# Gated recurrence on eight cores: the three loads of w issued from ScalarE's DMA queue

## The chip, the cores and the metric

The kernel runs on the 8 cores of one Trainium2 chip. Each core computes a part of the batch of its own, and no core waits for another. Each core has a TensorE (PE), a VectorE (DVE), a ScalarE (ACT), a GpSimd (POOL) and a SyncE (SP), and 16 DMA engines that move data from device memory to the core's SBUF and back. The time is device microseconds of the slowest core. Before, it was 163.9 us (median of 3 runs).

## What is computed

A gated recurrent layer over x (128 sequences, 64 steps, 256 features), conditioned on a second input, and added to x:

```
vz = video @ C_z + b_z;  vr = video @ C_r + b_r;  vh = video @ C + b
xz, xr, xh = x @ W_z, x @ W_r, x @ W           # for all steps
for each step t:
    z  = sigmoid(xz[t] + h @ U_z + vz)
    r  = sigmoid(xr[t] + h @ U_r + vr)
    hh = tanh(xh[t] + (r * h) @ U + vh)
    h  = (1 - z) * h + z * hh
    out[t] = x[t] + h
```

There are three gates, R, Z and H, and each has a matrix of every kind: u (times the state), w (times x) and c (times the condition, `cond` in the code).

## The kernel before

Each core takes 16 sequences and holds everything in SBUF: features lie on the 128 partitions, in two halves. The 64 steps form four chunks of 16. For each chunk and gate one PSUM bank (`pre`) holds the sums; a bank is first seeded with v (the c product plus bias, scaled), then the products of x with w are added for the whole chunk, and then each step adds its products with u. Every matrix is split into a high and a low part (`u_hi`, `u_lo`, `w_hi`, `w_lo`, the same for x), so a product is made of several matmuls. The scale of the parts is found on the chip from the largest entries of u (`u_max`, then a small matmul that brings the bound to all partitions, L323, then `exponent` and `scales`).

The engines have programs of their own and wait for each other by semaphores; each engine runs its instructions strictly in the order of the code.

SyncE (L222 to L239) issues all loads, in this order: u for R, Z and H (L225), `small` (condition and bias, L226), c for Z and H (L228), chunk 0 of x (L229), c for R (L230), w for Z, H and R (L232), and chunks 1 to 3 of x (L234). Each load of u, c, w or x is 256 KB, `small` is 19 KB. Then SyncE waits for results and stores them.

ScalarE (from L389) begins with the load of its function table (L411), then waits for the scales, makes `u_hi` for Z (L414), then `x_hi` of chunk 0 (`take_x_hi`, L394, when chunk 0 has landed), seeds a bank (`seed`, L402), makes `w_hi` for H (`high_of_w`, L408), seeds, makes `w_hi` for R and seeds the last bank. After that it runs the gates of the steps.

VectorE reduces each u as it lands (L476), computes the scales, makes `u_hi` and `u_lo` for R, then v for Z and H (L496, L500), `w_hi` for Z (L463), v for R and the low parts.

TensorE's order at the start: 12 matmuls on zeros that mark the banks and keep it busy (L300), the bound (L321, L323; the second waits for the three reductions), the products with c for Z and H (`times_c`, L308, each waits for its load of c), one matmul on zeros, the products with c for R (L308), two more on zeros (L300), and then the products of chunk 0 with w, 36 matmuls in the order Z, H, R (`project`, L291). Step 0 follows, and in the later steps the products of the next chunk with w are put between those with u.

Of the kernel before, what the change touches and what calls it, by code (L numbers as in the profile page):

```python
# [58 lines left out]

def gated_recurrence(nc, x, small, u_all, w_all, c_all, out):  # L60
    _, T, _, B = x.shape
    E = NC * P
    CHUNKS = T // CHUNK
    assert CHUNKS * CHUNK == T and CHUNK * NC * B * 4 == 2048 and u_all.shape == (P, 3, NC, E)

    with ExitStack() as ctx:
        def sb(name, shape, dt=F32):
            return ctx.enter_context(nc.sbuf_tensor(name, shape, dt))
# [4 lines left out]
        def sem(name):  # L73
            return ctx.enter_context(nc.semaphore(name))


        w_raw = sb("w_raw", [P, 3, NC, E])
# [55 lines left out]
        def sums(t, g):  # L133
            return pre[t // CHUNK % 2][g][:, t % CHUNK]
# [13 lines left out]
        def chunk_of(tensor, c):  # L148
            return tensor[:, c * CHUNK:(c + 1) * CHUNK]

        def scale_of(what, g):
            return scales[:, what, g:g + 1].bitcast(F32)
# [3 lines left out]
        w_loaded = [sem(f"w_loaded{g}") for g in range(3)]  # L156
# [38 lines left out]
        SEEDING = (Z, H, R)  # L195
# [26 lines left out]
        @block.sync  # L222
        def _(sp):
            for g in (R, Z, H):
                sp.dma_start(u_raw[:, g], u_all[:, g]).then_inc(u_loaded[g], 16)  # L225
            sp.dma_start(small_sb[:], small).then_inc(small_loaded, 16)  # L226
            for g in (Z, H):
                sp.dma_start(c_raw[:, g], c_all[:, g]).then_inc(c_loaded[g], 16)  # L228
            sp.dma_start(chunk_of(x_sb, 0), chunk_of(x, 0)).then_inc(x_loaded[0], 16)  # L229
            sp.dma_start(c_raw[:, R], c_all[:, R]).then_inc(c_loaded[R], 16)  # L230
            for g in SEEDING:
                sp.dma_start(w_raw[:, g], w_all[:, g]).then_inc(w_loaded[g], 16)  # L232
            for c in range(1, CHUNKS):
                sp.dma_start(chunk_of(x_sb, c), chunk_of(x, c)).then_inc(x_loaded[c], 16)  # L234

            for t0, n in STORES:

                sp.wait_ge(y_ready, 1 + [a + b for a, b in GROUPS].index(t0 + n))
                sp.dma_start(out[:, t0:t0 + n], y_sb[:, t0:t0 + n]).then_inc(y_stored, 16)  # L239

            sp.wait_ge(y_stored, 16 * len(STORES))
# [147 lines left out]
        @block.scalar  # L389
        def _(act):  # L390
            def take_x_hi(c):

                act.wait_ge(x_loaded[c], 16)
                nc.scalar.copy(chunk_of(x_hi, c), chunk_of(x_sb, c)).then_inc(x_hi_ready, 1)  # L394

            def seed(c, g):

                read = (c - 1) * CHUNK
                if read > 0:
                    ready, count = ((r_ready, read - 1), (gates_ready, 2 * read - 1), (hh_ready, read))[g]  # L400
                    act.wait_ge(ready, count)
                nc.scalar.copy(pre[c % 2][g][:].rearrange("p t m b -> p t (m b)"),  # L402
                               v[:, g].rearrange("p m b -> p (m b)").unsqueeze(1).to_broadcast(
                                   [P, CHUNK, NC * B])).then_inc(seeded[g], 1)

            def high_of_w(g):
                act.wait_ge(w_loaded[g], 16)
                nc.scalar.activation(w_hi[:, g], w_raw[:, g], ACT.Copy,  # L408
                                     scale=scale_of(OF_SUM, g)).then_inc(w_hi_ready[g], 1)

            nc.scalar.preload_act_table(ACT.Sigmoid)  # L411

            act.wait_ge(scales_ready, 4)
            nc.scalar.activation(u_hi[:, Z], u_raw[:, Z], ACT.Copy, scale=scale_of(OF_U, Z)).then_inc(u_hi_ready[Z], 1)  # L414
            take_x_hi(0)

            act.wait_ge(banks_marked, 1)
            act.wait_ge(v_ready, 1)
            seed(0, Z)
            high_of_w(H)  # L420
            seed(0, H)
            high_of_w(R)

            act.wait_ge(v_ready, 2)
            seed(0, R)
            back = []
            for what, g in ((BACK, R), (BACK, Z), (MINUS_BACK, Z), (BACK, H)):
                register = act.alloc_register()
                act.reg_load(register, scales[0:1, what, g:g + 1])
                back.append(register)  # L430
            back_r, back_z, minus_back_z, back_h = back

            for t in range(T):
                c, at = divmod(t, CHUNK)
                if t:

                    act.wait_ge(r_summed, t)
                    nc.scalar.activation(r, sums(t, R), ACT.Sigmoid, scale=back_r).then_inc(r_ready, 1)  # L438

                act.wait_ge(z_summed, t + 1)  # L440
                nc.scalar.activation(z[:], sums(t, Z), ACT.Sigmoid, scale=back_z).then_inc(gates_ready, 1)  # L441
                if t:
                    nc.scalar.activation(keep[:], sums(t, Z), ACT.Sigmoid,  # L443
                                         scale=minus_back_z).then_inc(gates_ready, 1)

                act.wait_ge(hh_summed, t + 1)
                nc.scalar.activation(hh, sums(t, H), ACT.Tanh, scale=back_h).then_inc(hh_ready, 1)  # L447

                if t == 0:
                    take_x_hi(1)  # L450
                if t < 3:
                    seed(1, SEEDING[t])
                if at == CHUNK - 2 and c + 2 < CHUNKS:
                    take_x_hi(c + 2)
                if at == CHUNK - 1 and c + 2 < CHUNKS:
                    seed(c + 2, SEEDING[0])
                if at < 2 and 1 <= c < CHUNKS - 1:
                    seed(c + 1, SEEDING[at + 1])
# [176 lines left out]
```

## Time and profile before

| | before |
|---|---|
| median of 3 runs | 163.9 us (162.89 to 163.95) |
| the profiled execution, its own time | 163.94 us |
| its span, slowest core (core 6) | 162.1 us |
| spans of all cores | 158.4 to 162.1 us |
| busy, TensorE / VectorE / ScalarE / GpSimd | 94% / 76% / 33% / 2% |
| bytes moved by DMA | 4.92 MB |

The span runs from the first to the last instruction of a core; the time of an execution holds a little more. The start, in which the loads land, fills about the first 23 us; the recurrence fills the rest. The granted clock is a share of TensorE's full clock of 2.4 GHz, and 0.50 is its lower level of 1.2 GHz. The busy share of DMA is the mean over the core's 16 DMA engines.

### The profile page before, as it was taken

The numbers are of one execution on the slowest core, as the hardware profiler recorded it, in microseconds if no ns is written. First come the engines' busy times: TensorE is split into PE (matmuls) and PEld (weight loads), VectorE is DVE, ScalarE is ACT, GpSimd is POOL, SyncE is SP. The second block draws the span as 40 slices with busy tenths as digits, with TensorE's granted clock in tenths as the row PEclk, the third lists the DMA queues.
The fourth block names the chain that finished last, engine by engine and source line by source line (L and its number), as shares of the span: only waits on it lengthen the run. The fifth ranks groups of instructions, "written<-read, shape, count | busy, mean of one in ns | idle before, by whom it ended". The sixth has DMA issues, their size and how long they took to land.

```text
span 162.1 us, 7052 instructions; the slowest of 8 cores (158.4 to 162.1 us)
## 1 busy us (share of the span) xinstructions
PE 153.1 (94%) x2951; PEld 125.2 (77%) x2951; DVE 122.5 (76%) x804; ACT 52.8 (33%) x274; POOL 3.9 (2%) x7
## 2 busy tenths in 40 slices
PE   8496999999999999999999999999999899999993
PEld 2385998888788787878787878787887688888883
DVE  0453548888787888888788888887888788787874
ACT  3015245322333553223334542233323223322231
POOL 2006000000000000000000000000000000000000
PEclk9955589999999999999999999999999955555555
DMA  5789000000000010000000100000000100000100
GB/s 146 195 156 341 8 4 2 4 6 0 4 6 0 9 64 0 4 6 0 4 4 0 71 4 2 4 4 4 2 4 4 65 4 0 6 4 0 53 0 20
DMA packets 2911, 4.92 MB, mean 30 GB/s; under 512 B 704, under 2 KB 832, under 8 KB 2880
## 3 DMA queue, kind: packets, MB, share of 16 engines
q1 hardware_dynamic: 2880, 4.48, 9.9%
q8 instruction: 23, 0.38, 1.0%
q14 instruction: 8, 0.07, 0.1%
HBM read 3.43 MB, written 1.05 MB: 28 GB/s over the span
## 4 chain that ended last, share of the span: by engine, by line
PE 87%; DMA 6%; DVE 2%; SPq 2%; issue 1%; ACT 1%; DVEq 0%
PE pre L269 57%; PE pre L291 17%; PE pre L261 10%; DMA c_raw<-c 6%; PE r_ps L308 1%; SPq L225 1%; SPq L228 1%; PE pre L300 1%; DVE frames L527 0%; ACT r_ps L438 0%; DVE frames L552 0%; DVE rh_lo L530 0%; SPq L229 0%; SPq L226 0%; DVE frames L549 0%
## 5 line engine op out<-in xcount | busy, mean ns | idle before, releaser
L269 PE MATMUL pre<-frames,u_hi 128*128 128x48 f16 x1500 | 93.6, 192 | 1.9 <-DVE frames L527 0.5
L269 PEld LDWEIGHTS pre<-frames,u_hi 128*128 128x128 f16 x1500 | 63.5, 100 | 20.1 <-DVE frames L527 1.8
L269 PE MATMUL pre<-frames,u_lo 128*128 128x48 f16 x756 | 52.5, 190 | 0.0
L269 PEld LDWEIGHTS pre<-frames,u_lo 128*128 128x128 f16 x756 | 34.3, 100 | 3.1
L438 ACT ACTIVATE r_ps<-pre 128x32 f32<-128x32 f32 x63 | 11.5, 182 | 52.3 <-PE pre L261 52.3
L447 ACT ACTIVATE hh_ps<-pre 128x32 f32<-128x32 f32 x64 | 11.6, 182 | 29.2 <-PE pre L261 26.9
L527 DVE TENSOR_TENSOR frames<-r_ps,h_all 128x32 f16<-128x32 f32 x63 | 12.0, 191 | 10.7 <-ACT r_ps L438 9.3
L533 DVE SCALAR_TENSOR_TENSOR frames<-z,hh_ps 128x32 f16<-128x32 f32 x63 | 11.8, 188 | 8.9 <-ACT hh_ps L447 3.1
L441 ACT ACTIVATE z<-pre 128x32 f32<-128x32 f32 x64 | 12.6, 197 | 13.7 <-PE pre L269 11.8
L261 PE MATMUL pre<-rh_lo,u_hi 128*128 128x16 f16 x252 | 16.5, 174 | 0.0
L261 PE MATMUL pre<-q_lo,u_hi 128*128 128x16 f16 x256 | 16.0, 171 | 0.0
L291 PE MATMUL pre<-x_lo,w_hi 128*128 128x256 f32 x48 | 15.0, 361 | 0.0
L291 PE MATMUL pre<-x_hi,w_lo 128*128 128x256 f32 x48 | 14.9, 359 | 0.0
L291 PE MATMUL pre<-x_hi,w_hi 128*128 128x256 f32 x48 | 14.8, 365 | 0.0
L530 DVE TENSOR_TENSOR rh_lo<-rh,frames 128x32 f16<-128x32 f32 x63 | 12.1, 192 | 2.2
L552 DVE TENSOR_TENSOR frames<-s,frames 128x32 f16<-128x32 f32 x62 | 11.9, 192 | 2.1
L568 DVE TENSOR_TENSOR frames<-h_all,frames 128x32 f16<-128x32 f32 x62 | 11.9, 192 | 2.1
L261 PEld LDWEIGHTS pre<-rh_lo,u_hi 128*128 128x128 f16 x252 | 10.7, 99 | 2.9
L549 DVE TENSOR_TENSOR frames<-keep,h_all 128x32 f16<-128x32 f32 x62 | 11.9, 192 | 1.0
L443 ACT ACTIVATE keep<-pre 128x32 f32<-128x32 f32 x63 | 12.1, 192 | 0.0
L561 DVE TENSOR_TENSOR frames<-s,frames 128x32 f16<-128x32 f32 x62 | 11.9, 192 | 0.0
L550 DVE TENSOR_TENSOR s<-keep,h_all 128x32 f32<-128x32 f32 x62 | 11.4, 184 | 0.0
(49 smaller groups left out, 139.2 us busy)
## 6 DMA issues: line engine op xcount, KB each, us to landing
x_sb<-x_t SPq DMA_DIRECT2D x4, 256.0 KB, 7.9
u_raw<-u SPq DMA_DIRECT2D x3, 256.0 KB, 3.8
c_raw<-c SPq DMA_DIRECT2D x3, 256.0 KB, 5.9
w_raw<-w SPq DMA_DIRECT2D x3, 256.0 KB, 9.7
out<-y_sb SPq DMA_DIRECT2D x3, 256.0 KB, 2.1
out<-y_sb SPq DMA_DIRECT2D x1, 192.0 KB, 1.9
out<-y_sb SPq DMA_DIRECT2D x1, 48.0 KB, 1.6
small_sb<-small SPq DMA_DIRECT2D x1, 19.0 KB, 5.2
```

The lines of the kernel that those rows point to most:

```text
L261: mm = nc.tensor.matmul(sums(t, g)[:, m], weights[:, g, k, m * P:(m + 1) * P], moving[:, k], start=False, stop=last and k == NC - 1, skip_ ...
L269: mm = nc.tensor.matmul(out_wide, weights[:, g, k, m * P:(m + 1) * P], framed[name][:, k, part], start=False, stop=False, skip_group_check ...
L291: mm = nc.tensor.matmul(chunk_sums(c, g, m), weights[:, g, k, m * P:(m + 1) * P], chunk_of(moving, c)[:, :, k], start=False, stop=False, s ...
L441: nc.scalar.activation(z[:], sums(t, Z), ACT.Sigmoid, scale=back_z).then_inc(gates_ready, 1)
L443: nc.scalar.activation(keep[:], sums(t, Z), ACT.Sigmoid, scale=minus_back_z).then_inc(gates_ready, 1)
L527: nc.vector.tensor_tensor(rh_hi[:], r, h_all[:, t - 1], ALU.mult).then_inc(rh_made, 1)
L530: nc.vector.tensor_tensor(rh_lo[:], rh[:], rh_hi[:], ALU.subtract).then_inc(rh_lo_ready, 1)
L533: nc.vector.scalar_tensor_tensor(out=place, in0=z[:], scalar=STATE, in1=hh, op0=ALU.mult, op1=ALU.mult).then_inc(q_made, 1)
L549: nc.vector.tensor_tensor(s_hi[:], keep[:], h_old, ALU.mult).then_inc(s_made, 1)
L552: nc.vector.tensor_tensor(s_lo[:], s[:], s_hi[:], ALU.subtract).then_inc(s_lo_ready, 1)
L561: nc.vector.tensor_tensor(h_hi[:], s[:], q_hi[:], ALU.add).then_inc(h_made, 1)
L568: nc.vector.tensor_tensor(h_lo[:], h_new, h_hi[:], ALU.subtract).then_inc(h_lo_ready, 1)
```

## The change

The loop over SEEDING (Z, H, R) that issues the loads of w leaves SyncE's program and stands as ScalarE's first instructions, ahead of the load of the function table. The same bytes go to the same places and count up the same semaphores. ScalarE's loads go through a DMA queue of its own.

```diff
@@ SyncE
                 sp.dma_start(c_raw[:, g], c_all[:, g]).then_inc(c_loaded[g], 16)
             sp.dma_start(chunk_of(x_sb, 0), chunk_of(x, 0)).then_inc(x_loaded[0], 16)
             sp.dma_start(c_raw[:, R], c_all[:, R]).then_inc(c_loaded[R], 16)
-            for g in SEEDING:
-                sp.dma_start(w_raw[:, g], w_all[:, g]).then_inc(w_loaded[g], 16)
             for c in range(1, CHUNKS):
                 sp.dma_start(chunk_of(x_sb, c), chunk_of(x, c)).then_inc(x_loaded[c], 16)
@@ ScalarE
                 nc.scalar.activation(w_hi[:, g], w_raw[:, g], ACT.Copy,
                                      scale=scale_of(OF_SUM, g)).then_inc(w_hi_ready[g], 1)
 
+            for g in SEEDING:
+                nc.scalar.dma_start(w_raw[:, g], w_all[:, g]).then_inc(w_loaded[g], 16)
             nc.scalar.preload_act_table(ACT.Sigmoid)
 
             act.wait_ge(scales_ready, 4)
```

SyncE's program at the start, where every load is issued, before:

```order
L225 DMA u_raw<-u 128x512 x3
L226 DMA small_sb<-small 128x38
L228 DMA c_raw<-c 128x512 x2
L229 DMA x_sb<-x_t 128x512
L230 DMA c_raw<-c 128x512
L232 DMA w_raw<-w 128x512 x3
L234 DMA x_sb<-x_t 128x512 x3
```

and after the change (line numbers behind the removed loop shift by two):

```order
L225 DMA u_raw<-u 128x512 x3
L226 DMA small_sb<-small 128x38
L228 DMA c_raw<-c 128x512 x2
L229 DMA x_sb<-x_t 128x512
L230 DMA c_raw<-c 128x512
L232 DMA x_sb<-x_t 128x512 x3
```

The three loads of w are gone from this queue, and the later chunks of x stand right behind c for R. ScalarE's program at the start, before the change:

```order
L411 ACT_TABLE_LOAD
L414 ACTIVATE u_hi<-u_raw,scales 128x512
L394 CAST x_hi<-x_sb 128x512
L402 COPY pre<-v 128x512
L408 ACTIVATE w_hi<-w_raw,scales 128x512
```

and after it:

```order
L410 DMA w_raw<-w 128x512 x3
L411 ACT_TABLE_LOAD
L414 ACTIVATE u_hi<-u_raw,scales 128x512
L392 CAST x_hi<-x_sb 128x512
L400 COPY pre<-v 128x512
L406 ACTIVATE w_hi<-w_raw,scales 128x512
```

The three loads stand ahead of the table load; the rest keeps its order.

## Rows read from the trace of the kernel before

**Rows 1.** Spans by core: length of the span and mean granted clock

```profile
core 6: 162.1 us, clock 0.860
core 7: 159.8 us, clock 0.869
```

**Rows 2.** Chain of waits of core 6, start: start us, length us, what

```profile
4.00 9.51 DMA c_raw<-c
...
16.36 6.48 PE pre L291 x36
```

**Rows 3.** Chain of waits of core 7, start

```profile
8.15 3.16 PE hh_ps L308 x16
11.31 0.43 PE pre L300
11.74 1.52 PE r_ps L308 x8
13.26 0.85 PE pre L300 x2
14.11 6.45 PE pre L291 x36
```

**Rows 4.** Chain of waits of core 2, start

```profile
4.00 9.99 DMA c_raw<-c
...
16.83 5.07 PE pre L291 x36
```

**Rows 5.** By stretch, core 6: stretch, length, PEclk, DMA share, GB/s

```profile
2.00:4.00 2.00, 1.00 0.90 262
...
8.00:10.00 2.00, 0.50 0.97 99
...
14.00:16.00 2.00, 0.50 1.01 387
...
20.00:22.00 2.00, 0.72 0.00 0
```

**Rows 6.** By stretch, core 7, the same columns

```profile
2.00:4.00 2.00, 1.00 1.13 265
...
8.00:10.00 2.00, 0.65 1.01 358
```

**Rows 7.** Timeline of core 6, start: start us, us, instruction [idle before <-releaser]

```profile
6.73 0.69 DVE L476 TENSOR_REDUCE u_max<-u_raw 128x1 f32<-128x512 f32 x1 [1.08 <-DMA u_raw<-u]
...
7.47 0.59 PE L323 MATMUL r_ps<-u_max,ones 128*128 128x3 f32 x2 [2.22 <-DVE u_max L476]
...
8.08 3.57 PE L308 MATMUL hh_ps<-small_sb,c_raw 128*128 128x16 f32 x16
...
8.71 0.72 ACT L414 ACTIVATE u_hi<-u_raw,scales 128x512 f16<-128x512 f32 x1 [6.70 <-DVE scales L489]
...
12.10 0.62 ACT L394 CAST x_hi<-x_sb 128x512 fp32r<-128x512 f32 x1 [2.67 <-DMA x_sb<-x_t]
12.62 0.58 ACT L402 COPY pre<-v 128x512 f32<-128x512 f32 x1
...
13.64 1.86 PE L308 MATMUL r_ps<-small_sb,c_raw 128*128 128x16 f32 x8 [1.57 <-DMA c_raw<-c]
...
14.18 0.83 DVE L463 TENSOR_SCALAR w_hi<-w_raw,scales 128x512 fp32r<-128x512 f32 x1 [2.01 <-DMA w_raw<-w]
```

**Rows 8.** Core 6, c_raw, then w_raw: issues (duration ns, first and last start), landing

```profile
L228 SPq DMA_DIRECT2D c_raw<-c x2: 432/432/432, 2.6 to 3.0; - x2
...
DMA to landing us min/median/max: 5.4/5.9/9.5
...
L232 SPq DMA_DIRECT2D w_raw<-w x3: 433/1369/1846, 4.5 to 6.8; - x3
...
DMA to landing us min/median/max: 8.7/9.7/9.9
```

**Rows 9.** Timeline of core 7: the wait for chunk 0 of x

```profile
9.76 0.62 ACT L394 CAST x_hi<-x_sb 128x512 fp32r<-128x512 f32 x1 [1.13 <-DMA x_sb<-x_t]
```

## The prediction

> **What bounds the kernel now.** I read the spans by core first. The eight cores run the same program, and the metric is the slowest: core 6 with 162.1 us, its neighbour core 7 with 159.8 [rows 1]. Then the chain of waits of core 6 over its first 24 us, because the change touches only the start. It holds a DMA of 9.51 us, the load of c[R], which lands at 13.51; the products with c[R] follow, two warming matmuls, and the 36 products with w (6.48), which begin at 16.36 and end at 22.84 [rows 2]. From there to the end of the span are 162.1 - 22.84 = 139.3 us. On core 7 it is 159.8 - 20.56 = 139.2 [rows 1, 3]. So everything behind the w products is the same on these cores, and a core's time is decided by when the w products end. The question is how the change moves 22.84.
>
> Core 7 has another chain there. From 8.15 on TensorE runs without a pause: 3.16 us for the products with c[Z] and c[H], 0.43 for a warming matmul, 1.52 for those with c[R], 0.85 for two more warming matmuls, and the w products from 14.11 [rows 3]. No later load holds it. So I read the DMA by stretch on both cores, which lie next to each other. From 2 to 4 us they move the same, 262 and 265 GB/s. From 8 to 10 core 6 gets 99 and core 7 358; from 14 to 16, late in the loads, core 6 reaches 387. On core 6 the busy share is 0.90 to 1.01 in all three stretches [rows 5, 6]: with **one** queue the engines already have work all the time, and what varies is how fast a packet is served. The first chunk of x lands at 12.1 on core 6 [rows 7] and at 9.7 on core 7 [rows 9]. Core 2 has the pattern of core 6: its c[R] lands at 4.00 + 9.99 = 13.99 [rows 4]. This stage is bound by the loads, and order in line is all that the kernel controls.
>
> **Places in line on core 6.** All loads but small are 256 KB each and go through one queue in program order. Landings, from the rows on who waited and from issue plus time to landing: u[H], the third, 6.73 [rows 7]; c[Z] and c[H] between 8.0 and 8.9 (issued at 2.6 and 3.0, 5.4 or 5.9 us to landing) [rows 8]; x0 12.10, the sixth [rows 7]; c[R] 13.51, the seventh [rows 2]; w[Z] 14.18, the eighth [rows 7]; and w[R], the tenth, at 6.8 + 8.7 = 15.5 [rows 8], with w[H] between them.
>
> **The change, part by part.** (a) The issues on ScalarE. SP takes 0.43 us for a w load, and up to 1.85 where it is held up behind earlier ones [rows 8]. So three on ScalarE cost between 1.3 and 5.5 us. Now ScalarE waits 6.70 us for the scales, until 8.71 [rows 7], so its table load was done at 2.01; behind three issues it is done between 3.3 and 7.5, still ahead of 8.71. Cost: nothing, and that cover grows if the scales come later.
>
> (b) What is gained by w being early. On core 6 w[Z] lands at 14.18 and its scaling takes 0.83 us, until 15.0 [rows 7]. The w products begin at 16.36, held by c[R], so w is not what they wait for. On core 7 nothing but TensorE's own work stands in the chain there [rows 3]. SP issues x1 to x3 earlier, but they still stand behind c[R] in its queue, and nothing in the chain of either core waits for them. Gain: nothing.
>
> (c) What is lost: the loads that the start does wait for get company. The trace of before has no stretch with two such queues, so I bound it. Lower end: w gets only what SP's queue leaves over, and all stays where it is, 0 us (a gain is priced among the rivals, at -2.1). Upper end: w is served no later than equally, so that all three w loads are through when u[H] is. Then u[H] is the sixth load to land, c[Z] the seventh, c[H] the eighth, x0 the ninth and c[R] the tenth. If the same bytes flow at the same pace, each lands when the load in that place lands now: u[H] 12.10, c[Z] 13.51, c[H] 14.18, c[R] 15.5. I take the upper end: w is issued from 0.7 us on, beside u, and nothing in the kernel ranks one queue below the other.
>
> The Trainium skill speaks against this change too: "DMA: Bandwidth & Descriptors", in Queues, rings and completion order and in Issuing engines are not separate DMA queues, says that a DMA engine takes turns between the queues that have work and that a second issuing engine saves only issue time. By that rule the sum is the upper end; by the row on the busy share alone, which agrees that there is no idle engine to use, it could lie anywhere between the two ends.
>
> (d) The sum on core 6, along TensorE's program order. u[H] at 12.10; its reduction 0.69 (6.73 to 7.42 now); the bound's matmul at 12.84, for 0.59. c[Z] at 13.51 is later, so the c products start 0.14 behind it at 13.65 (as 13.51 to 13.64 now). Sixteen of them take 3.57 us [rows 7], to 17.22, and c[H] is there in time. Then the chain of core 7 holds, where nothing pauses: 0.43, 1.52 and 0.85 [rows 3], to 20.02; c[R] at 15.5 is no longer late. The w products so begin at 20.02 instead of 16.36: **+3.66 us**. What was cover is gone: now the c products of Z and H run while c[R] is on its way, and afterwards they stand behind it. VectorE and ScalarE stay off the path: the first seed now ends at 13.20, 1.55 us after the c products of Z and H [rows 7], and so near 18.8 then, ahead of 20.02; x0, ninth and so before 15.5, feeds an x_hi that is needed only at 20.02.
>
> (e) The clock. On core 6 the granted clock is 1.00 from 2 to 4 us and 0.50 (the lower level, 1.2 GHz) from 8 to 16, after TensorE stood waiting for u[H] [rows 7]; it is 0.72 from 20 to 22, so it comes back while the w products run [rows 5]. With u[H] later it has fallen by then too, so I price the c products at the slow 3.57. The 36 w products took 6.48 us on core 6 and 5.07 on core 2, depending on when the clock came back in them [rows 2, 4]; I put the new value between, at 5.9: **-0.6 us**.
>
> Sum: +3.66 - 0.6 = +3.1 us. The profiled execution took 163.94 us, which is 1.84 over its span of 162.1 and practically the median of 163.9. Forecast: 163.9 + 3.1 = **167.0 us**. Core 7, by the same places, has u[H] at x0's 9.7, its w products at 9.7 + 0.74 + 0.59 + 3.57 + 0.43 + 1.52 + 0.85 = 17.4 instead of 14.11, and with 3.3 us more a span of 163.1, below core 6's [rows 1, 3, 9].
>
> **The rivals.** *The second queue is not felt* (no change, 163.9): w is served in gaps. For it: at 2 to 4 us a share of 0.90 leaves a tenth free. Against it: a tenth of two stretches is far less than three loads need, and later the share is 0.97 to 1.01 [rows 5].
>
> *The starved core is starved less* (about 165): if the wait of core 6 from 8.9 to 12.1 for its sixth load is a chance of who is ahead in the pair, and two queues even it out, core 6 comes to stand like core 7, with w products from 17.4, +1.0 us: 164.9. Halfway between both cores it is +2.3, or 166.2, which the forecast's range takes in. For it: both cores of a pair start level [rows 5, 6]. Against it: cores 2 and 6 both show the long wait [rows 2, 4], so it looks like a steady outcome of two cores pulling together.
>
> *Two queues move more in total* (faster): core 6 shows 387 GB/s in one stretch [rows 5]. If packets of two queues overlap and each core gets 340 from 2 us on, u[H] as sixth of 262 KB (1.57 MB) lands at 6.6, and then the path is that of core 7: 6.6 + 0.74 + 0.4 to 0.6 + 3.57 + 2.80 = 14.2 instead of 16.36, or -2.1 us: 161.8. It pays only if u[H] lands before about 7.1 (1.6 us saved, 1%); at 300 it lands at 7.2 and the time is 162.4. Against it: at 2 to 4 us, with both cores fresh, each moves 262 to 265 and no more [rows 5, 6].
> The Trainium skill's "HBM Reference" (Specifications) gives about 358 GB/s a core when both cores of a pair stream; by that figure, an estimate, u[H] would land near 6.4 and this rival would hold, but the trace shows less in every stretch but two.
>
> **How the numbers follow.** The forecast has 0.66: from half of the long wait gone (12.1 - 8.9 = 3.2, so 1.6 less: 165.4) up to all of the 3.66, no gain from the clock and half a microsecond more, as c[R] differs between cores 2 and 6 (168.1). Not felt has 0.12, evened out wholly 0.13, more in total 0.09. A measurement of this kernel tells about 1% from no change: 162.3 to 165.5. Faster 0.09, same 0.25, slower 0.66. The range of 8 in 10 runs from just below no change, 163.5, to 168.1 + 0.5 for another spread over the cores = 168.6; the likeliest case alone gives 165.4 to 168.6.
>
> **What would show it.** Right: the third reduction of u starts 3 to 5 us later, near 12 on the slowest core; the c products start behind c[Z], not behind the bound; TensorE's pause ahead of c[R]'s products is gone, and the chain names c[Z] or u[H] in place of c[R]; w is landed long before it is read; the first w product is near 20, and from the last one to the end it is still 139.3 us. Wrong: u[H] still at about 6.7; or DMA rates over 300 GB/s on both cores from 2 to 8 us.

## The result and the profile after

The changed kernel takes 165.32 us (median of 4 runs, 165.11 to 165.66) against 163.61 us for the kernel before in the same comparison (162.89 to 163.95). The ratio is 1.0113, with a 95% interval of 1.0071 to 1.0155: slower by 1.1%. The profiled execution took 165.39 us.

The spans by core, to set beside [rows 1]:

```profile
core 1: 163.3 us, clock 0.869
...
core 5: 163.5 us, clock 0.860
core 6: 162.8 us, clock 0.857
core 7: 162.7 us, clock 0.866
```

Before, the spans lay between 158.4 and 162.1 us; now all eight lie between 162.4 and 163.5. Core 6, the slowest before, lost 0.7 us, and its neighbour core 7 lost 2.9. The slowest is now core 5.

The two queues, from the page (queue, kind: packets, MB, share of 16 engines):

```profile
q1 hardware_dynamic: 2448, 3.69, 7.4%
q10 hardware_dynamic: 432, 0.79, 1.9%
```

The second queue, q10, carries the 0.79 MB of w and nothing else.

The chain of waits of core 5 at the start (start us, length us, what), which answers to [rows 2] and [rows 3]:

```profile
2.76 8.68 DMA c_raw<-c
11.44 0.14 issue
11.57 3.57 PE hh_ps L306 x16
15.14 0.43 PE pre L298
15.57 1.52 PE r_ps L306 x8
17.09 0.85 PE pre L298 x2
17.94 6.29 PE pre L289 x36
```

On this core the chain no longer waits for c[R], which lands while TensorE works. It waits for c[Z], which lands at 11.44, and then TensorE runs without a pause to the w products, from 17.94 to 24.23. Before, these ended at 22.84 on the slowest core. The difference is 1.39 us; the span grew by 163.5 - 162.1 = 1.4 and the execution by 165.39 - 163.94 = 1.45. From 24.23 to the end are 163.5 - 24.23 = 139.3 us, as before. So the whole loss is made in the first 24 us.

Not every core is held by c[Z]. On cores 0, 3, 5 and 6 the chain names c[Z], on core 7 it names u[H], and on cores 1, 2 and 4 it still names c[R], as on the slower cores before. Core 1 has the latest w products of all, and its span is within 0.2 us of the longest:

```profile
4.11 11.40 DMA c_raw<-c
...
15.64 1.86 PE r_ps L306 x8
...
18.36 5.75 PE pre L289 x36
```

There c[R] lands at 15.51 (15.22 and 15.07 on cores 2 and 4), 0.4 to 0.8 us after TensorE is free for it.

The timeline of core 5 (start us, us, instruction, [idle before <-releaser]), for [rows 7]:

```profile
0.72 1.37 ACTq L410 DMA_DIRECT2D w_raw<-w  x3
...
2.12 1.28 ACT L411 ACT_TABLE_LOAD   x1 [2.12 <-issue]
...
9.49 0.69 DVE L476 TENSOR_REDUCE u_max<-u_raw 128x1 f32<-128x512 f32 x1 [0.89 <-DMA u_raw<-u]
...
10.23 0.59 PE L321 MATMUL r_ps<-u_max,ones 128*128 128x3 f32 x2 [4.41 <-DVE u_max L476]
...
11.46 0.72 ACT L414 ACTIVATE u_hi<-u_raw,scales 128x512 f16<-128x512 f32 x1 [8.06 <-DVE scales L489]
```

The third reduction waits for u[H] until 9.49 (6.73 before on core 6). Issuing three loads costs ScalarE 1.37 us and its table load ends at 3.40, with 8.06 us to spare ahead of the scales.

How the two queues share the engines is seen best on core 0, from the loads of u_raw (first) and of w_raw (second). The rows are the issues (duration ns, first to last start) and the time from issue to landing:

```profile
L225 SPq DMA_DIRECT2D u_raw<-u x3: 383/424/425, 0.7 to 1.6; - x3
...
DMA to landing us min/median/max: 4.5/6.1/7.7
```

```profile
L410 ACTq DMA_DIRECT2D w_raw<-w x3: 400/453/462, 0.7 to 1.6; - x3
...
DMA to landing us min/median/max: 4.7/6.3/7.9
```

Each load of w was issued with a load of u and landed 0.2 us behind it. On this core nothing reads w until 15.58, and all of it is in SBUF by 1.6 + 7.9 = 9.5: it came six microseconds early, at the cost of u.

The rates by stretch on cores 6 (first) and 7 (second), as in [rows 5] and [rows 6] (stretch, length, PEclk, DMA share, GB/s):

```profile
8.00:10.00 2.00, 0.50 0.93 266
10.00:12.00 2.00, 0.50 0.83 115
```

```profile
8.00:10.00 2.00, 0.99 0.96 285
10.00:12.00 2.00, 0.50 1.17 321
```

The stretch in which one core of the pair is starved is still there (115 beside 321), but it has moved from 8 to 10 us to 10 to 12, to where core 6 loads x0. There TensorE is busy with the c products from 11.25 on, so on core 6 the wait is covered; on cores 1, 2 and 4, which are behind in their pairs too (the pairs are 0 and 1, 2 and 3, 4 and 5, 6 and 7), it is covered but for the 0.4 to 0.8 us above.

### The profile page after: what moved, and what is told of

Read it like the earlier page. It is cut to its first block, busy times and chain, and to the rows that moved or that the text cites. A ratio compares the mean times of both kernels' runs of the same rounds, so it can differ in the third digit from the quotient of the medians.

```text
span 163.5 us, 7052 instructions; the slowest of 8 cores (162.4 to 163.5 us)
## 1 busy us (share of the span) xinstructions
PE 153.2 (94%) x2951; PEld 125.2 (77%) x2951; DVE 122.6 (75%) x804; ACT 53.0 (32%) x274; POOL 3.9 (2%) x7
## 4 chain that ended last, share of the span: by engine, by line
PE 88%; DMA 5%; DVE 2%; issue 1%; SPq 1%; ACT 1%; DVEq 0%
PE pre L267 57%; PE pre L289 17%; PE pre L259 10%; DMA c_raw<-c 5%; PE hh_ps L306 2%; PE r_ps L306 1%; PE pre L298 1%; SPq L225 1%; DVE frames L527 0%; ACT r_ps L438 0%; SPq L226 0%; DVE frames L552 0%; DVE rh_lo L530 0%; DVE frames L549 0%; DVE s L550 0%
## 5 line engine op out<-in xcount | busy, mean ns | idle before, releaser
L527 DVE TENSOR_TENSOR frames<-r_ps,h_all 128x32 f16<-128x32 f32 x63 | 12.1, 192 | 10.7 <-ACT r_ps L438 9.3
L259 PE MATMUL pre<-rh_lo,u_hi 128*128 128x16 f16 x252 | 16.5, 174 | 0.0
L530 DVE TENSOR_TENSOR rh_lo<-rh,frames 128x32 f16<-128x32 f32 x63 | 12.1, 192 | 2.2
L533 DVE SCALAR_TENSOR_TENSOR q<-z,hh_ps 128x32 f32<-128x32 f32 x63 | 11.4, 180 | 0.1
```

The lines of the kernel that those rows point to most:

```text
L259: mm = nc.tensor.matmul(sums(t, g)[:, m], weights[:, g, k, m * P:(m + 1) * P], moving[:, k], start=False, stop=last and k == NC - 1, skip_ ...
L527: nc.vector.tensor_tensor(rh_hi[:], r, h_all[:, t - 1], ALU.mult).then_inc(rh_made, 1)
L530: nc.vector.tensor_tensor(rh_lo[:], rh[:], rh_hi[:], ALU.subtract).then_inc(rh_lo_ready, 1)
L533: nc.vector.scalar_tensor_tensor(out=place, in0=z[:], scalar=STATE, in1=hh, op0=ALU.mult, op1=ALU.mult).then_inc(q_made, 1)
```

## The experiments

Theory 1 is that of the prediction: the start is bound by its loads, two queues are served in turn, and w ahead of u[H] and c delays both. The main rivals are that the second queue or ScalarE's issues cost something in themselves, and that only u[H], or only c[R], matters.

| run | edit | median us | ratio to the kernel before | 95% interval |
|---|---|---|---|---|
| the change | w on ScalarE's queue | 165.32 | 1.0113 | 1.0071 to 1.0155 |
| e1 | one queue, u and w in turn | 166.21 | 1.0136 | 1.0092 to 1.0180 |
| e2 | w on ScalarE's queue, after u[H] has landed | 164.75 | 1.0058 | 1.0032 to 1.0083 |
| e3 | only w[Z] early | 165.18 | 1.0075 | 1.0048 to 1.0103 |
| e6 | the change, and x1 to x3 too | 168.39 | 1.0288 | 1.0238 to 1.0339 |
| e7 | c on ScalarE's queue, w at its old place | 164.63 | 1.0069 | 1.0044 to 1.0095 |
| e4 | before, c[R] ahead of x0 | 164.19 | 1.0000 | 0.9972 to 1.0029 |
| e8 | before, a small early load from x | 163.67 | 0.9993 | 0.9965 to 1.0022 |
| e5 | before, c[R] ahead of x0, late loads held back | 161.91 | 0.9891 | 0.9857 to 0.9926 |
| e9 | before, late loads held back | 162.02 | 0.9912 | 0.9881 to 0.9944 |
| e10 | e5 with the hold one load shorter | 161.99 | 0.9911 | 0.9875 to 0.9946 |

The kernel before was timed anew beside each set of runs, between 163.61 and 164.01 us, so ratios are compared, not medians.

### One queue, the same order (e1)

Against the kernel before, no load is issued by ScalarE; SyncE's own order is changed:

```diff
-            for g in (R, Z, H):
+            for g, late in zip((R, Z, H), SEEDING):
                 sp.dma_start(u_raw[:, g], u_all[:, g]).then_inc(u_loaded[g], 16)
+                sp.dma_start(w_raw[:, late], w_all[:, late]).then_inc(w_loaded[late], 16)
...
-            for g in SEEDING:
-                sp.dma_start(w_raw[:, g], w_all[:, g]).then_inc(w_loaded[g], 16)
```

> All loads on SyncE's queue again, but each load of w stands right behind a load of u (u[R], w[Z], u[Z], w[H], u[H], w[R], then small, c, x0, c[R]). Theory 1 (what counts is how many bytes are served ahead of u[H] and c): this is the order in which the two queues were served, so u[H] lands near 9.3 as with the change, the w products begin near 18 and the time is 165.3 us, within 0.5. Rival (the second queue itself costs: two queues disturb each other, SyncE's issues get longer): with one queue the time goes back to 163.6, and u[H] lands near 6.7.

The ratio is 1.0136, the same loss as with the change within the intervals. The median of 166.21 is 0.4 us outside the stated half microsecond, the kernel before being 164.01 in this set. On core 7, the slowest, the third reduction (timeline):

```profile
9.85 0.69 DVE L475 TENSOR_REDUCE u_max<-u_raw 128x1 f32<-128x512 f32 x1 [2.31 <-DMA u_raw<-u]
```

On the eight cores it starts between 8.92 and 9.85; with the change, between 8.68 and 10.55. So a second queue is not needed for the loss: the order of the bytes makes it. The rival, that with one queue the time goes back to 163.6, is out. The slowest core of this run is held by c[R] and not by c[Z], as core 1 is with the change: on core 7 it lands at 16.12, and the w products begin at 18.97.

### w on the second queue, but behind u (e2)

Against the change, ScalarE waits for u[H] ahead of its loads:

```diff
+            nc.scalar.preload_act_table(ACT.Sigmoid)
+            act.wait_ge(u_loaded[H], 16)
             for g in SEEDING:
                 nc.scalar.dma_start(w_raw[:, g], w_all[:, g]).then_inc(w_loaded[g], 16)
-            nc.scalar.preload_act_table(ACT.Sigmoid)
```

> As with the change, but ScalarE waits until u[H] has landed before it issues the three loads of w, so that they meet c, x0 and c[R] only. Theory 1: u[H] lands at 6.3 to 7.2 as before, the c products begin near 8; x0 and c[R] get company and c[R] lands up to 2 us later than the 13.5 of before on the core that is behind in its pair, so the time is between 163.6 and 165.4, most likely 164.5. Rival (only the delay of u[H] costs; c[R] has slack because the c products stand ahead of it): 163.6.

The time, 164.75, is near what was expected, but not for the reason given. The chain of waits of core 7, the slowest:

```profile
1.63 5.96 DMA u_raw<-u
...
7.61 8.62 DMA w_raw<-w
...
16.89 6.58 PE pre L289 x36
```

u[H] is back at 7.6 on this core (6.6 to 7.8 on all, against 6.1 to 7.2 before), but w, issued only then and sharing with c, x0 and c[R], takes 8.62 us, and now w is what the first w product waits for. On seven of eight cores the chain names w; only on core 4 does it name c[R], as expected. u[H] was thus freed but for about half a microsecond, and half of the loss was left. Taking w out of u's way helps; issuing it so late turns it into a wait of its own.

### One of three loads early (e3)

```diff
+            nc.scalar.dma_start(w_raw[:, Z], w_all[:, Z]).then_inc(w_loaded[Z], 16)
             nc.scalar.preload_act_table(ACT.Sigmoid)
...
-            for g in SEEDING:
+            for g in SEEDING[1:]:
                 sp.dma_start(w_raw[:, g], w_all[:, g]).then_inc(w_loaded[g], 16)
```

> Only w[Z] is issued by ScalarE ahead of everything; w[H] and w[R] stay in SyncE's queue at their old place. Theory 1: a third of the bytes is moved ahead, u[H] lands one place later (about 7.6 instead of 6.7) and a third to a half of the loss shows: 164.1 to 164.5 us. Rival (that ScalarE issues a load at all costs, or the second queue): the whole loss, 165.3.

The median of 165.18 is 0.7 us over the stated range, and the ratio of 1.0075 is two thirds of the change's, more than a third to a half. The third reduction starts between 7.2 and 8.6 us (before: 6.1 to 7.2), about the one place later that was expected. The slowest core's chain of waits (core 5):

```profile
4.29 10.99 DMA c_raw<-c
...
18.13 5.25 PE pre L291 x36
```

c[R] lands at 15.28 there (13.99 at most before), and it bounds the start as in the kernel before. So on the cores that are behind in their pair one early load already costs through c[R]. The time alone does not tell the theories apart, since the intervals of e3 and of the change overlap; the landing of u[H] does.

### More beside the change (e6), and c in w's place (e7)

e6 takes x1 to x3 from SyncE too:

```diff
             for g in SEEDING:
                 nc.scalar.dma_start(w_raw[:, g], w_all[:, g]).then_inc(w_loaded[g], 16)
+            for c in range(1, CHUNKS):
+                nc.scalar.dma_start(chunk_of(x_sb, c), chunk_of(x, c)).then_inc(x_loaded[c], 16)
```

> The change, and ScalarE also issues x1 to x3 behind its loads of w, so that c, x0 and c[R] have company as well. Theory 1 (queues served in turn): u[H] lands near 9.3 as with the change, each load behind it shares with one of x1 to x3, so c[Z] lands some 0.8 us and c[H] 1.5 us later than with the change; the w products begin 1 to 2 us later, time 166.5. Rival (loss comes from u[H] alone, all else is covered): 165.3 as with the change.

It takes 168.39 us: the direction of theory 1, but the step beyond the change is 1.75% (1.0288 against 1.0113), some 2.9 us where 1.2 were expected. The chain of core 0, the slowest:

```profile
2.69 12.00 DMA c_raw<-c
...
14.82 3.56 PE hh_ps L304 x16
```

u[H] is where it was with the change (the reduction starts at 8.37 to 10.23), but c[Z] lands at 14.69 instead of 11.44. So the loss is not from u[H] alone. What the expectation lacked is that the slow stretch of a core in the pair now falls into the load of c: from 8 to 12 us core 0 moves 131 to 138 GB/s and core 1, its neighbour, 361 to 362, and the chain's wait for c ends 3.2 us later, not 0.8. ScalarE's next load behind w is x1, so by equal turns a load of x stands beside c[Z] here.

e7 leaves w where it was in the kernel before and lets ScalarE issue c:

```diff
+            for g in (Z, H, R):
+                nc.scalar.dma_start(c_raw[:, g], c_all[:, g]).then_inc(c_loaded[g], 16)
             nc.scalar.preload_act_table(ACT.Sigmoid)
```

> ScalarE issues the three loads of c in place of those of w; w stays in SyncE's queue behind x0. Theory 1: u[H] lands near 9 again since three loads go beside it, but c is there with it, so TensorE runs from the bound straight through the c products: bound at 9.8 to 10.1, w products from 16.8 to 17.1 on all cores, span 162 and time 163.6 to 164.3. That two queues cost in themselves would be 165.3.

The w products begin between 16.30 and 16.95 on seven cores and at 17.66 on core 7, where u[H] is latest. The chain there:

```profile
1.63 8.28 DMA u_raw<-u
...
17.66 6.31 PE pre L288 x36
```

The time is 164.63, 0.3 us over the range stated, and the ratio 1.0069. The start is where theory 1 puts it, and below the 165.3 of the rival. c is there as soon as the bound is known (on cores 2 and 6 the chain names the load of `small`, not u[H]); but u[H] is as late as with w beside it, and 0.7% is lost against the kernel before.

### What is the long wait of the core that is behind? (e4, e8)

The prediction worked with places in line, and the sixth place was late because core 6 waited from 8.9 to 12.1 for it. e4 puts another load in that place:

```diff
-            sp.dma_start(chunk_of(x_sb, 0), chunk_of(x, 0)).then_inc(x_loaded[0], 16)
             sp.dma_start(c_raw[:, R], c_all[:, R]).then_inc(c_loaded[R], 16)
+            sp.dma_start(chunk_of(x_sb, 0), chunk_of(x, 0)).then_inc(x_loaded[0], 16)
```

> The kernel before, with the load of c[R] put ahead of the load of x0; nothing else is changed. Theory 1 (place in line): on the core that is behind in its pair c[R] lands at 12.1 or earlier, x0 at 13.5, the w products begin near 15.1 instead of 16.4, and the time falls by 0.8 to 1.3 us, to 162.5. If the long wait belongs to x0 and not to the sixth place, c[R] lands near 9.7 and x0 waits instead, with x0 bounding the start. Rival (c[R] was not what held the slowest core): 163.6.

The time did not move (1.0000, 0.9972 to 1.0029): a miss on the time, and a hit on the question. Core 0 is behind in its pair in this run. Its rows are the landing of the loads of c, then the rates by stretch, then its timeline:

```profile
L229 SPq DMA_DIRECT2D c_raw<-c x1: 432/432/432, 3.5 to 3.5; - x1
...
DMA to landing us min/median/max: 5.3/5.9/6.8
```

```profile
8.00:10.00 2.00, 0.81 0.91 169
10.00:12.00 2.00, 0.50 0.72 95
12.00:14.00 2.00, 0.50 0.91 268
```

```profile
13.36 0.62 ACT L394 CAST x_hi<-x_sb 128x512 fp32r<-128x512 f32 x1 [3.86 <-DMA x_sb<-x_t]
14.35 1.26 DVE L463 TENSOR_SCALAR w_hi<-w_raw,scales 128x512 fp32r<-128x512 f32 x1 [3.16 <-DMA w_raw<-w]
```

c[R], now the sixth, landed by 3.5 + 6.8 = 10.3, and the slow stretch (95 GB/s) came after it, with x0, which landed at 13.36. The long wait goes with the load of x0, not with the sixth place.

The other runs say the same. Take the loads in the order of issue, two queues in equal turns, and count off their bytes by the rates of each quarter of a microsecond: this gives an estimate of the rate at which the 256 KB whose turn is x0 were moved. On exactly one core of each pair it is 92 to 106 GB/s before (sixth in line), 93 to 105 in e4 (seventh), 91 to 103 after the change and 91 to 113 in e1 (ninth in both), and 81 to 98 in e7 (seventh). On the other core of the pair it is 308 to 399. In the kernel before, the core that is ahead has its slow load later: x1, at 120 to 147 GB/s, where the core that is behind gets 397 to 408.

Freeing c[R] gave nothing, because w[Z] was the next to hold the start. On core 0 it came at 14.35, 0.2 us later than on core 6 before. On core 3, the slowest, it came at 14.77, and its scaling on VectorE took 1.59 us while GpSimd made `x_lo` (14.80 to 16.07); on core 1 after the change, where GpSimd was idle, the same scaling took 0.48. The w products began at 15.5 to 16.5 on the cores that are behind.

Is it the first access to x that is slow? e8 adds a load of 64 bytes from every eighth row of x at the very start, on ScalarE's queue:

```diff
+            nc.scalar.dma_start(touch[:], x[::8, 0, 0]).then_inc(touched, 16)
             nc.scalar.preload_act_table(ACT.Sigmoid)
```

> The kernel before; ScalarE first issues a load of 64 bytes from every eighth row of x into a spare tile, which is otherwise not used. It asks why x0 takes about 3 us on one core of each pair. If it is the first access to x, the touch takes it off the path: x0 lands near 9.7 on all cores, c[R] near 10.4, the slowest span falls by 1.5 us and the time to 162. If not (two cores of a pair pulling together), no change: 163.6 to 164.2.

No change (0.9993). Core 3 still has its slow stretch, beside core 2 (rates by stretch, core 3 first):

```profile
8.00:10.00 2.00, 0.50 0.90 105
```

```profile
8.00:10.00 2.00, 0.64 1.04 387
```

So a first access of this size does not take the stretch off. That two cores of a pair draw on one source is what these rates suggest (105 + 387 here, 99 + 358 in [rows 5] and [rows 6], 115 + 321 after the change), but the sum is not fixed: in e1, from 12 to 14 us, both cores of a pair are slow at once (130 on core 6, 118 on core 7). Which core of a pair is behind differs from run to run: it was core 6 in the first profile and core 7 in e1. Why the core that is behind falls into it with x0 is open.

### The opposite of the change: late loads later (e5, e9, e10)

If w ahead of its time costs, w and x1 to x3 held back should gain. In e5 SyncE waits for w[Z] before it goes on (c[R] also stands ahead of x0, as in e4):

```diff
             for g in SEEDING:
                 sp.dma_start(w_raw[:, g], w_all[:, g]).then_inc(w_loaded[g], 16)
+                if g == Z:
+                    sp.wait_ge(w_loaded[Z], 16)
```

> The kernel before with c[R] ahead of x0, and SyncE waits until w[Z] has landed before it issues w[H], w[R] and x1 to x3. Theory: the neighbour that is ahead takes rate from the one behind with loads that it does not need yet; held back, x0 and w[Z] land on the slower core near 12.5 instead of 13.1 to 14.4, the w products start near 15.0 on all cores, and the time falls to 162.6, faster than before. Rival (the wait belongs to x0 itself, whatever the neighbour does, or the later w[H] and w[R] come too late): 163.6 to 165.

It takes 161.91 us, better than the 162.6 expected, 0.9891 (0.9857 to 0.9926) of the kernel before, and the spans lie between 158.1 and 160.1. The rates by stretch of core 0, which is behind, and then of core 1:

```profile
8.00:10.00 2.00, 0.55 0.92 173
10.00:12.00 2.00, 0.50 0.54 168
```

```profile
8.00:10.00 2.00, 0.92 0.89 329
10.00:12.00 2.00, 0.50 0.19 33
```

Core 1 has what it needs and stands still from 10 to 12 (33 GB/s). Counted off as for e4, x0 is moved at 135 to 168 GB/s on the cores that are behind (121 to 136 in e9, 127 to 170 in e10), against 92 to 106 before. x0 lands at 9.8 to 11.4 us on all cores (9.3 to 13.0 before), and no core waits any more for c[R]. The chain of core 2, the slowest, is now the one that only the quick cores had in [rows 3]:

```profile
2.57 5.60 DMA c_raw<-c
...
14.67 6.00 PE pre L293 x36
```

e9 takes the hold alone, without the swap of c[R] and x0:

> The kernel before with only one of the two edits of e5: SyncE waits until w[Z] has landed before it issues w[H], w[R] and x1 to x3; x0 stays ahead of c[R]. If holding back the late loads is what helps the slower core of a pair, x0 and c[R] land there about 1 to 1.5 us earlier than the 12.1 and 13.5 of before, c[R] still bounds it (w products near 15.3) and the time is 162.6 to 163.0. If both edits are needed together, 163.6; if the hold alone does it all, 161.9.

It takes 162.02 us (0.9912), below the 162.6 to 163.0 expected and the same as e5 within the intervals: the hold does it all, and the swap adds nothing that can be told. On core 6 c[R]'s products start at 11.58 instead of 13.64. Its chain shows what the hold costs in return:

```profile
12.08 3.92 DMA w_raw<-w
...
16.03 0.72 ACT w_hi L410
...
17.29 3.18 PE pre L293 x24
```

w[H] lands only at 16.0 and TensorE waits for it between the Z and the H products; even so the w products end at 20.47 there instead of 22.84. The 24 of them behind that wait ran at the higher clock (granted 1.00 from 18 to 20 us), 3.18 us for 24 against 6.48 for 36 in [rows 2].

e10 ends the hold of e5 at x0 instead of w[Z]:

```diff
-                    sp.wait_ge(w_loaded[Z], 16)
+                    sp.wait_ge(x_loaded[0], 16)
```

> As e5 (c[R] ahead of x0), but the hold ends when x0 has landed, one load earlier than w[Z]. w[H] lands about 0.7 us earlier, so ScalarE's wait for it (0.5 to 2.0 us in e5) shrinks, but the neighbour's loads meet w[Z] of the slower core: between 161.5 and 162.4, about the 161.9 of e5. If it goes back to 163.6, the hold has to cover w[Z] too.

161.99 us, 0.9911: no difference to e5. Where exactly the hold ends does not matter within one load. These three beat the kernel before and the change; e5 has the lowest median. A part of the gain may come from the core's own late loads, which no longer follow c[R] and x0 at once, and a part from its neighbour's. Since all cores run the same program, these runs do not part the two.

## Why the prediction was right, and where it was off

The forecast was 167.0 us, 1.9% slower, with a range of 163.5 to 168.6; it is 165.32, 1.1% slower. The direction held, and so did the part of the mechanism that made the forecast: w beside u delays u[H] and c, and so the w products. The size was overstated, by one term of the sum. The time lies in the range, but next to 165.4, the lower end of the forecast's own case, and the rival of the starved core came nearer in number with 164.9.

**(a) ScalarE's issues: nothing.** As predicted. They took 1.37 us, near the lower bound, and the cover ahead of the scales grew from 6.70 to 8.06 us.

**(b) No gain from an early w.** As predicted: it is in SBUF near 9.5 us and first read at 15.58 on core 0.

**(c) Equal turns between the queues.** As predicted, the upper end of the two bounds: pairs of u and w land 0.2 us apart. e1 shows the same loss with one queue, so order in line is the cause. The Trainium skill ("DMA: Bandwidth & Descriptors", Queues, rings and completion order) says that a DMA engine takes turns between the queues that it has work for. The landings on core 0, 4.5/6.1/7.7 us beside 4.7/6.3/7.9, agree.

**(c) The places in line: the step that failed.** "If the same bytes flow at the same pace, each lands when the load in that place lands now: u[H] 12.10, c[Z] 13.51, c[H] 14.18, c[R] 15.5." u[H] landed at 9.3 on core 6 and 9.5 on core 5, c[Z] at 11.1 and 11.4. The 12.10 was read off x0, which stood sixth, and held the slow stretch of a core that is behind in its pair. e4 shows that this stretch goes with x0: with c[R] in the sixth place it landed by 10.3 and x0 waited instead, and the bytes counted off in five programs give the same. Core 7, which was ahead, had x0 in sixth place at 9.7 [rows 9], within half a microsecond of where u[H] came. The prediction had that number and used it for core 7 alone.

**(d) The chain of TensorE.** On core 5 right in each of its lengths: 0.14, 3.57, 0.43, 1.52 and 0.85 behind the landing of c[Z], and c[R] no longer in it. Starting from 11.44 instead of 13.51 it ends at 17.94 instead of 20.02. So +1.58 us in place of +3.66. That c[R] is no longer late fails on cores 1, 2 and 4. It lands there at 15.07 to 15.51, as the 15.5 of the prediction has it, but the c products of Z and H end at 14.3 to 14.5 and not at 17.22, so c[R] is what their w products wait for. This follows from the step above: with c[Z] earlier than forecast, the cover ahead of c[R] ends earlier. For core 7 the sum gave a start of 17.4 and a span of 163.1; measured were 18.11 and 162.7. That the span came so near is luck: the start was 0.7 later, and the w products took 5.28 us in place of the 6.45 of [rows 3].

**(e) The clock.** Predicted -0.6; core 5, now the slowest, took 6.29 where core 6, the slowest before, took 6.48: -0.2. Core 6 itself took 5.51. How early the clock comes back in the w products differs by core: from 20 to 22 us core 3 had it fully and core 5 not at all (rates by stretch, core 3 first, PEclk in the third column):

```profile
20.00:22.00 2.00, 1.00 0.00 0
```

```profile
20.00:22.00 2.00, 0.50 0.00 0
```

Core 3 needed 5.29 us for the 36 products and core 5 needed 6.29. The slowest core is the one for which this falls badly, so a mean over cores was the wrong value for it. +1.58 - 0.19 = +1.39 is the loss. This error of 0.4 went against the 2.1 by which (c) missed, and hid a part of it.

**The rivals.** "Not felt" is out by (c). "Two queues move more in total" is out: u[H] lands at 8.7 to 10.6, not before 7.1. "The starved core is starved less" came half true: the slowest start, 18.36 on core 1, lies between its 17.4 and the forecast's 20.0, and the eight spans drew together from a spread of 3.7 us to 1.1. But not because two queues even out the pair, as the rival had it: one core of the pair still gets 115 GB/s beside 321. The slow stretch moved behind c[Z], where the c products cover it in full on core 6 and in the main on cores 1, 2 and 4.

## What to carry to other kernels

Where a start is bound by its loads and the DMA engines are busy with one queue, expect a second queue to reorder the bytes and not to add any: here cores 6 and 7 together moved some 6.8 MB by 16 us, before and after (from the rates by stretch), and three loads put beside those of u moved u[H] from 6.1 to 7.2 us out to 8.7 to 10.6. Here loads that were not needed yet were better held back by a wait than issued early: 0.9 to 1.1% gained, against 1.1% lost. When landings are read off a table of places, each one has to be looked at for a stall that belongs to that load and would not move with the place.

## What the runs showed of the hardware that was not expected

Neighbouring cores that load the same kind of tiles at once do not share evenly: for about 2 us one gets 84 to 115 GB/s and the other 314 to 374 (10 to 12 us after the change), and which one differs from run to run. The stretch comes when x0 has its turn, in whatever place that is; why is open. Freeing one wait on the slower core, as in e4, gave nothing, and letting both cores pause in their late loads, as in e5, gave 1.1%. Issue itself has a small price beside another issuer: SyncE's load of `small` took 0.43 us to issue before and up to 0.69 after the change. The chains of cores 0, 3 and 5 pass through it, but it does not show in the landing of c[Z]: 11.09 on core 3, with 0.69, and 11.11 on core 6, with 0.43.
